# Key projection evicted before mixing tiles 10 and 11; Laplacian rows, deviations and transposes placed later among the projections

**Profiler page.** One profiled execution on the slowest core, in us unless ns is written; L12 is line 12 of the kernel. 1 busy time (PEld: TensorE's weight loads), 2 busy tenths in 40 slices (PEclk: granted clock), 3 DMA queues, 4 the chain that ended last, 5 costly groups with the idle time before them and its releaser, 6 DMA issues.

```text
span 1148.5 us, 18286 instructions
## 1 busy us (share of the span) xinstructions
PE 984.2 (86%) x7232; PEld 742.9 (65%) x7232; DVE 722.8 (63%) x1404; ACT 503.2 (44%) x806; POOL 192.4 (17%) x134
## 2 busy tenths in 40 slices
PE   5889999979969997999799699979665359999992
PEld 2675885667658665866576587658454348877882
DVE  3766826873884688288739855882787616475641
ACT  4753833643462365236424633652243024444430
POOL 0003010100210211021002102110403313333432
PEclk9899999989989998999899899989787579999997
DMA  7029012013101400230141014002133074657652
GB/s 271 2 73 386 22 56 74 1 38 129 39 1 55 148 1 1 91 114 1 37 128 39 0 43 149 14 1 92 38 138 138 1 275 84 195 117 234 133 63 37
DMA packets 39010, 99.33 MB, mean 86 GB/s; under 512 B 5922, under 2 KB 6178, under 8 KB 34834
## 3 DMA queue, kind: packets, MB, share of 16 engines
q1 hardware_dynamic: 30066, 70.82, 17.8%
q0 software_dynamic: 8864, 27.40, 9.6%
HBM read 58.23 MB, written 35.78 MB: 82 GB/s over the span
## 4 chain that ended last, share of the span: by engine, by line
PE 58%; DVE 19%; ACT 7%; DMA 7%; issue 6%; POOL 2%; SPq 1%; DVEq 0%; ACTq 0%; POOLq 0%
PE bank L457 13%; PE bank L459 12%; PE bank L458 12%; PE bank L466 7%; DVE mix_lo L1139 3%; PE bank L550 3%; DMA w_raw<-in_w 3%; DMA xw<-in_wcond 3%; PE bank L582 2%; PE bank L641 2%; DVE zt L1309 2%; PE bank L627 2%; DVE mixed_even L1133 2%; DVE yc L1304 1%; DVE mixed_odd L1133 1%
## 5 line engine op out<-in xcount | busy, mean ns | idle before, releaser
L457 PE MATMUL bank<-mix_hi,p_hi 128*128 128x512 f32 x384 | 161.9, 422 | 58.3 <-ACT kr L900 52.7
L458 PE MATMUL bank<-mix_lo,p_hi 128*128 128x512 f32 x384 | 155.3, 404 | 0.0
L459 PE MATMUL bank<-mix_hi,p_lo 128*128 128x512 f32 x384 | 155.1, 404 | 0.0
L457 PEld LDWEIGHTS bank<-mix_hi,p_hi 128*128 128x128 f32 x384 | 75.9, 198 | 80.3 <-issue 61.2
L466 PE MATMUL bank<-xw 128*128 128x512 f32 x224 | 104.8, 605 | 3.8 <-DMA xw<-in_wcond 3.8
L1263 DVE TENSOR_TENSOR att<-bank,decay 128x512 f32<-128x512 f32 x128 | 81.2, 682 | 20.6 <-PE bank L582 16.4
L1598 POOL DMA_INDIRECT out_rows<-res,tok_i x32 | 66.9, 2092 | 148.1 <-DVE res L1482 140.8
L1534 POOL TENSOR_TENSOR rdec<-kr,rpow 128x512 f32<-128x512 f32 x24 | 31.5, 1337 | 342.4 <-ACT zt L896 252.7
L459 PEld LDWEIGHTS bank<-mix_hi,p_lo 128*128 128x128 f32 x384 | 75.4, 196 | 17.1
L458 PEld LDWEIGHTS bank<-mix_lo,p_hi 128*128 128x128 f32 x384 | 75.8, 197 | 13.9
L1523 POOL TENSOR_TENSOR att<-x1h 128x512 f32<-128x512 f32 x28 | 42.9, 1542 | 230.2 <-DVE du L1168 137.7
(11 more groups left out here) (169 smaller groups left out, 2231.4 us busy)
## 6 DMA issues: line engine op xcount, KB each, us to landing
w_raw<-in_w SPq DMA_DIRECT2D x16, 1024.0 KB, 14.2
slots<-du POOLq DMA_DIRECT2D x8, 1032.0 KB
rows_sb<-slots SPq DMA_DIRECT2D x8, 1032.0 KB, 4.9
xw<-in_x SPq DMA_DIRECT2D x32, 256.0 KB, 3.0
xw<-in_wcond SPq DMA_DIRECT2D x32, 256.0 KB, 3.5
x1h<-in_x SPq DMA_DIRECT2D x8, 1024.0 KB, 4.9
out_rows<-x1h SPq DMA_DIRECT2D x8, 1024.0 KB, 6.1
x1h<-x1h SPq DMA_DIRECT2D x16, 224.0 KB, 4.3
```

The lines of the kernel that those rows point to most:

```text
L457: pe.matmul(dst, lhs_hi, rhs_hi, start=start, stop=False)
L458: pe.matmul(dst, lhs_hi, rhs_lo, start=False, stop=False)
L459: return pe.matmul(dst, lhs_lo, rhs_hi, start=False, stop=stop)
```

**Starting point.**

| | before |
|---|---|
| time, median of 3 runs | 1150.64 us (1150.0 to 1150.78) |
| profiled execution, its own time | 1150.41 us |
| span of the profile | 1148.5 us |
| TensorE matmul busy | 984.2 us, 86% |
| VectorE busy | 722.8 us, 63% |
| ScalarE busy | 503.2 us, 44% |
| GpSimd busy | 192.4 us, 17% |
| mean granted TensorE clock | 0.926 |
| DMA moved | 99.33 MB, mean 86 GB/s |
| chain that ended last | PE 58%, DVE 19%, ACT 7%, DMA 7%, issue 6% |

**Computes.**

```python
h   = einsum('bct,bcd->bdt', x, weights[subjects])        # conditioning product
xx  = shift(h) - h                                        # one step back in time
v, k, r, g = [(h + xx * maa_p) @ Wp.T for p in 'v k r g'] # four mixed projections
y   = scan over 4 chunks of 128: (r@k * decay) @ v + r @ state * decay
x   = x + (groupnorm(y) * gelu(g)) @ Wo.T                 # attention output, residual
du  = zX * lap_x(x) + zY * lap_y(x) + zR * x * (1 - x)    # Laplacian rows
idx = argmax(softmax(du @ Wr + br)); pos = running count per expert
out = x + gate * (relu(du @ W1[idx] + b1) @ W2[idx] + b2) # 8 experts, 512 slots each
```

**Modification.** No instruction is added or taken away; the order within the streams of three engines is changed. On ScalarE the two Laplacian factors at the top of the body move behind `mix_high` of tiles 4 and 5, and `deviation` of the last chunk moves from behind tile 5 to behind `mix_high` of tile 6; the eviction of projection K stands ahead of `mix_high` of tiles 10 and 11 instead of between them, with Laplacian factor 2 behind both; tiles 8 and 9 go ahead of `z_high` 1 and 2. On VectorE both `normalize` calls stand later, Laplacian row 0 stands behind the first of them, row 1 behind `mixed_tile` 10 and 11 instead of ahead of `mixed_low` 8 and 9, and `z_low` 3 behind row 2. On TensorE the transposes and router products inside projection G stand some products later.

```diff
--- before.py
+++ after.py
@@ -683,10 +683,10 @@
 
                     def between_g(tt, m):
                         if (b - 2).exists():
-                            if (tt, m) in ((0, 1), (0, 3), (1, 2), (2, 0)):
-                                du_transpose(b - 2, ((0, 1), (0, 3), (1, 2), (2, 0)).index((tt, m)))
-                            if (tt, m) in ((1, 1), (1, 3), (2, 2), (3, 0)):
-                                logits(b - 2, ((1, 1), (1, 3), (2, 2), (3, 0)).index((tt, m)))
+                            if (tt, m) in ((0, 3), (1, 1), (2, 0), (2, 2)):
+                                du_transpose(b - 2, ((0, 3), (1, 1), (2, 0), (2, 2)).index((tt, m)))
+                            if (tt, m) in ((1, 3), (2, 1), (3, 0), (3, 2)):
+                                logits(b - 2, ((1, 3), (2, 1), (3, 0), (3, 2)).index((tt, m)))
 
                     project(b, PV_, HIGH, free_v, between_v)
                     project(b, PK_, LOW, free_k)
@@ -933,49 +933,48 @@
                 if now:
                     h_scaled(b, 4)
                     h_scaled(b, 5)
-                if lap:
-                    lap_factor(b - 2, 0)
-                    lap_factor(b - 2, 1)
+                    mix_high(b, 4)
                 if before:
                     deviation(b - 1, KT - 2)
                 if now:
-                    mix_high(b, 4)
+                    mix_high(b, 5)
+                    if not before:
+                        p_high(PR_)
+                if lap:
+                    lap_factor(b - 2, 0)
+                if now:
+                    h_scaled(b, 6)
+                    h_scaled(b, 7)
+                if lap:
+                    lap_factor(b - 2, 1)
                 if before:
                     z_high(b - 1, 0)
                 if now:
-                    mix_high(b, 5)
+                    mix_high(b, 6)
                 if before:
                     deviation(b - 1, KT - 1)
-                elif now:
-                    p_high(PR_)
-                if now:
-                    h_scaled(b, 6)
-                    h_scaled(b, 7)
-                    mix_high(b, 6)
-                if before:
-                    z_high(b - 1, 1)
                 if now:
                     mix_high(b, 7)
                     proj_evac(b, PV_, HIGH)
                     if not before:
                         p_high(PG_)
+                    h_scaled(b, 8)
+                    h_scaled(b, 9)
+                    mix_high(b, 8)
+                    mix_high(b, 9)
                 if before:
+                    z_high(b - 1, 1)
                     z_high(b - 1, 2)
                 if is_last(b - 1):
                     du_evac(b - 2)
                 if now:
-                    h_scaled(b, 8)
-                    h_scaled(b, 9)
-                    mix_high(b, 8)
-                    mix_high(b, 9)
                     h_scaled(b, 10)
                     h_scaled(b, 11)
+                    proj_evac(b, PK_, LOW)
+                    mix_high(b, 10)
+                    mix_high(b, 11)
                 if lap:
                     lap_factor(b - 2, 2)
-                if now:
-                    mix_high(b, 10)
-                    proj_evac(b, PK_, LOW)
-                    mix_high(b, 11)
                 if before:
                     z_high(b - 1, 3)
                 elif now:
@@ -1315,18 +1314,15 @@
                 if now:
                     mixed_tile(b, 4)
                     mixed_tile(b, 5)
-                if before:
-                    normalize(b - 1, KT - 2)
-                if now:
                     mixed_low(b, 4)
-                if before:
-                    z_low(b - 1, 0)
-                if now:
                     mixed_low(b, 5)
                     if not before:
                         p_low(PR_)
                     mixed_tile(b, 6)
                     mixed_tile(b, 7)
+                if before:
+                    z_low(b - 1, 0)
+                    normalize(b - 1, KT - 2)
                 if lap:
                     dve.wait_ge(s_halo, (b - 2).at(96, 96))
                     dve.wait_ge(s_scat, (b - 2).at(64, N_ZERO))
@@ -1334,30 +1330,27 @@
                 if now:
                     mixed_low(b, 6)
                     mixed_low(b, 7)
-                if before:
-                    normalize(b - 1, KT - 1)
-                    z_low(b - 1, 1)
-                if is_last(b - 1):
-                    router(b - 2, 0)
-                if now:
                     if not before:
                         p_low(PG_)
                     mixed_tile(b, 8)
                     mixed_tile(b, 9)
+                    mixed_low(b, 8)
+                    mixed_low(b, 9)
+                if before:
+                    z_low(b - 1, 1)
+                    normalize(b - 1, KT - 1)
+                if is_last(b - 1):
+                    router(b - 2, 0)
+                if now:
+                    mixed_tile(b, 10)
+                    mixed_tile(b, 11)
                 if lap:
                     laplacian(b - 2, 1)
-                if now:
-                    mixed_low(b, 8)
-                    mixed_low(b, 9)
-                    mixed_tile(b, 10)
-                    mixed_tile(b, 11)
-                if before:
-                    z_low(b - 1, 2)
                 if now:
                     mixed_low(b, 10)
                     mixed_low(b, 11)
                 if before:
-                    z_low(b - 1, 3)
+                    z_low(b - 1, 2)
                 if now:
                     if not before:
                         p_low(4)
@@ -1365,6 +1358,8 @@
                     mixed_tile(b, 13)
                 if lap:
                     laplacian(b - 2, 2)
+                if before:
+                    z_low(b - 1, 3)
                 if now:
                     mixed_low(b, 12)
                     mixed_low(b, 13)
```

**After the run.** Change in run time: -3.1%.

| | before | after |
|---|---|---|
| time, median | 1150.71 us (1150.0 to 1150.97, 4 runs) | 1115.32 us (1114.06 to 1116.54, 4 runs) |
| ratio, 95% interval | | 0.9693 (0.9677 to 0.971) |
| span of the profile | 1148.5 us | 1112.5 us |
| TensorE busy | 984.2 us | 977.8 us |
| VectorE, ScalarE busy | 722.8, 503.2 us | 722.0, 501.6 us |

A forecast was written before the change was run, and what follows sets the result against it. The prediction took TensorE to bound the image loop. 27 us for six images and some 4 us for those without Laplacian rows gave 1150.6 - 31 = about 1119 us, between 1099 and 1137.

The forecast's parts named there:

- The row and the eviction's place: K's eviction stands behind tile 10's mix_high, which waits for VectorE behind Laplacian row 1 (2.9 us); the change removes that dependence.
- Start of R: Projection R, behind K's eviction: forecast to start at about 336 instead of 341.7 in the image read.
- the wait of K's second bank for the late deviation: In projection K: the last chunk's deviation ends near 323.8 and holds K by about 2 us, already in the 336.
- Full clock behind the wait: At the start of R: about 2.4 us saved for an image if the dozen slow matmuls run at full clock.
- the way to a slower kernel: Half-clock stretches behind new short TensorE waits, with late VectorE, cost 11 us an image against 10 regained: near 1157, chance 0.06 slower.
- What is given back: Per image: R waits about 1 us, the output product about 2 us, router's first steps up to 0.5 us closer to masks.
- The 4 us for the images without Laplacian rows: In the image loop, images that have no Laplacian rows: some 4 us saved on top of the six others.
- one of 27 us: In the image loop: about 4.5 us net gain for each of six images, 27 us together.

**Why the prediction was right, and where its terms were off.**

**The cause of the gain.** After projection K, TensorE waited 8.0 us in each of six images for ScalarE to empty K's first bank, before projection R could write it. ScalarE could not start, since the scaling of tile 11 stood ahead of the eviction and needed the low half of tile 9, which VectorE computed only behind a Laplacian row of 2.9 us. The change takes the row out of this chain and the mixing of tile 10 out of the eviction's way, and the wait becomes 1.1 us. With both moves alone made in the kernel before, the time was 0.9709 of it (0.968 to 0.9738), the whole change gave 0.9693 (0.9677 to 0.971): these two moves are the main cause.

**The row and the eviction's place, both named by the prediction: right, though it had the chain one link off.** It hung the eviction on the mixing of tile 10, which stood ahead of it. With the eviction moved ahead of tile 10 alone, 6.8 us of the wait were left and the ratio was 0.995: what held ScalarE was the scaling of tile 11 and, through it, the low half of tile 9. The prediction came out right since the row stood ahead of both. The row's move alone left 4.3 us and gave 0.9808; it took 3.7 us away and not 2.9, as the low half of tile 9 no longer ran beside GpSimd (0.69 us instead of 1.75). In waiting time the parts make the whole, 1.2 + 3.7 = 4.9 us of 8.0, and leave 3.1. An instruction that waits holds those behind it in its engine's stream that are ready: the eviction started at 341.0 although K's products had ended by 333.7. The Trainium skill, "PSUM — Partial Sum Buffer", section "Engine vs sequencer instructions", says that the queues of ScalarE, VectorE and GpSimd are strict first in, first out; this case's trace agrees, by these two times.

**Start of R, forecast at about 336 instead of 341.7: right.** From the first product of K to the first of R the kernel before took 341.71 - 321.82 = 19.9 us and the changed one 329.00 - 314.96 = 14.0 us, 5.9 us less where 5.7 was forecast. That includes the wait of K's second bank for the late deviation, forecast at about 2 us and measured at 1.5 us.

**Full clock behind the wait, 2.4 us for an image: right.** After the wait of 8.0 us twelve matmuls ran at a granted clock of 0.50 and took 5.2 us, where at full clock one starts every 0.23 us (12 in 2.7 us). In the changed kernel the clock stayed at 1.00 behind every wait of the six images. The longest of these is 1.5 us. So the way to a slower kernel that the prediction had named, a half-clock stretch behind each of the new short waits, did not come about. With the row's and the eviction's move alone the wait was 3.1 us, and in five of six images a half-clock stretch followed; the other moves of the change took no waiting away (26.2 and 26.1 us over six images), but cut it into shorter waits. Their share of the gain is about 1.5 us for an image (100.64 against 99.13 us, each from one traced execution; the first is one of the slower ones of its kernel). The waits in the loop fell by 4.9 us for an image (55.4 to 26.1 us over six). With the clock's 2.4 us that makes 7.3 us where an image became 6.7 us shorter; the 0.6 us between them, of which the 0.2 us inside R below are a part, were not followed further.

**What is given back: too large for each image.** Forecast were 1 us of waiting inside R, 2 us ahead of the output product and up to 0.5 us at the router's masks. Measured were 0.2 us, 1.4 us, and nothing that shows. The low half of tile 10 was forecast from the sum of VectorE's instructions ahead of it and came nearly in time: it was computed from 334.0 to 334.7, and R started tile 10 at 334.73, 0.41 us behind the matmul before it instead of 0.23. With the transposes put back an image took 99.04 us against 99.13. So the changed kernel was 39.4 us ahead when projection R of the last image began, 6.6 us for each of six images where 4.5 was forecast.

**The 4 us for the images without Laplacian rows: wrong.** Their two waits for the eviction were 1.9 and 2.9 us before and 1.7 and 3.4 us after; by the start of K in image 2 nothing had been won (216.12 us before, 216.20 after). This term and the undersized one of 27 us erred in opposite directions, so the 31 us forecast lie nearer to the 35.4 us measured than their parts do.

**The end: not foreseen.** 3.4 of the 39.4 us were lost in the last image and behind it: from its projection R to the end the kernel before took 383.3 us, the changed one 386.7 us. With the row's and the eviction's move alone it was 383.0 us, and with the transposes put back 386.9 us, one traced execution of each. That points to the other moves on VectorE and ScalarE (normalisation, deviation, the halves of z). The trace of the changed kernel shows longer waits there for the router (2.9 instead of 1.7 us for the counts, 4.2 instead of 3.0 us for the transposed rows) beside a shorter one for the decayed keys (10.5 instead of 11.6 us). Which move does it, and through which wait, stays open.

**A wait that is seen is not always one that costs.** The sum took the 1.5 us for which K's second bank stands as a loss. With the deviation ahead of the first z_high the bank was free in time, and the kernel became about 7 us slower: K then waited 2.8 us for tile 6, because the z_high behind the deviation feeds VectorE's z_low, normalisation and row, which stand ahead of tile 6's low half.

**What to carry to other kernels.**

When an engine waits for an eviction that is late, walk back through the stream of the evicting engine to the first instruction ahead of it that was itself waiting, and on through the engine that it waited for; move both: of a wait of 8.0 us one move alone took 1.2 us, the other 3.7 us, and both 4.9 us. Place long work that nobody needs soon (here a Laplacian row) behind the last instruction that another engine's stream hangs on. Where a wait cannot be taken away, it can pay to cut it into shorter ones: 3.1 us in one piece mostly brought a stretch at half clock, 1.5, 1.1 and 1.4 us did not. Before one takes away a short wait, look at which wait stands just behind it: the same stream order may feed both.

**What the runs showed of the hardware that was not expected.**

TensorE's clock after a wait did not follow the wait's length alone. Behind waits of 8.0, 6.8 and 4.3 us the first matmul of R lasted 0.76 to 0.77 us in all six images, and behind 1.1 us 0.47 us. Behind 4.0 us it was 0.76 to 0.77 us in five images; in the other it was still 0.47 us, and the half clock began a few matmuls later. Behind 3.1 us (the row's and the eviction's move alone) a half-clock stretch followed in five of six images, and in the last none: its R and output product took 759.06 - 736.93 = 22.1 us, those of the image before 660.56 - 636.97 = 23.6 us. And with the last deviation put earlier, a wait of 2.8 us inside K was followed by half clock in four of six images. With the two moves alone the time spread from 1116 to 1122 us, with a mean granted clock of 0.942 in the fastest execution and 0.934 to 0.937 in the others. That fits such stretches coming and going, but only one of these executions was traced.

A `mixed_low` that runs beside GpSimd's vertical sum takes 1.75 to 1.79 us instead of 0.69 us, before and after the change. In the kernel before this fell on tile 9, whose low half the late eviction hung on. One such pair in the changed kernel:

```profile
321.67 1.62 POOL L1518 TENSOR_TENSOR att<-x1h 128x512 f32<-128x512 f32 x1 [15.46 <-DVE du L1167]
```

```profile
322.04 1.79 DVE L1138 TENSOR_TENSOR mix_lo<-mixed_odd,mix_hi 128x512 fp32r<-128x512 f32 x1
```

The VectorE instruction starts at 322.04 and ends at 323.83, 0.54 us after GpSimd's, which ends at 323.29 (the profile's ends on GpSimd are rough). The Trainium skill, "SBUF — State Buffer", section "SBUF: two separate sides", says that a VectorE instruction with two inputs in SBUF and a GpSimd one that reads SBUF contend for a shared pair of ports: the first to start holds it for its whole length and the other is blocked. The trace agrees, with most of the 0.69 us spent after GpSimd's end.
